# Key and value projections of the last batch moved from a stage of their own to beside the query projections and the first maxima

## The edit

The first 24 blocks (batches 0 to 2) are projected where they were. The 8 blocks of the last batch become 32 late products (per block two for the keys and two for the values), which alternate between the banks 0 and 1. Four of them stand behind the four query projections, 24 among the 43 score units ahead of the second pass (one after each of five units of every nine), and the last four behind the last unit. The late blocks' buffers lie in space that is used later: the inputs and one pair of parts in `kst[3]`, the other pair and the split keys in `pexp_all` (the exponentials' buffer), the unsplit keys in `o_grp`, half of the value staging in `vst[1]`. ScalarE therefore waits for all stores (`context_stored`) ahead of its first exponential, TensorE for the last copied values ahead of the first scores, and the queue issues the ones rows of `kst[3]` last. The split weights now live through the whole kernel, and `gateT` takes the place of the unsplit weights. The diff, cut to its core:

```diff
+            v_st_late = [sb("v_st_late", [P, H // GH, VC, GH * HV], F32, sc),
+                         vst[1][:, :, :].rearrange("p (g c) f -> p g c f", g=H // GH)]
+        room = kst[3][:, :, :].rearrange("p r n -> p (r n)").bitcast(F32)
+        cT_late = [room[:, 1024 * i:1024 * (i + 1)].rearrange("p (k n) -> p k n", k=KT) for i in range(3)]
+        def late_parts(area):
+            both = area.bitcast(F16).rearrange("p (i k n) -> p i k n", i=2, k=KT)
+            return [both[:, i] for i in range(2)]
+        c_part_late = [late_parts(room[:, 3072:4096]), late_parts(pexp_all[:, 0:1024])]
+        k_part_late = [pexp_all[:, 1024 + 512 * i:1536 + 512 * i].bitcast(F16).rearrange("p (i n) -> p i n", i=2)
+                       for i in range(NKP)]
+        o_room = o_grp[:, :, :, :, :].rearrange("p g q h d -> p (g q h d)")
+        k_f_late = [o_room[:, 512 * i:512 * (i + 1)] for i in range(3)]
...
+        EARLY = (B - 1) * NPB
+        LATE_JOBS = [(n, part, i) for n in range(EARLY, len(proj_blocks)) for part in ("k", "v") for i in range(2)]
+        LATE_BESIDE = {0: 1, 1: 1, 2: 1, 3: 1}
+        LATE_PERIOD, LATE_IN_PERIOD = 9, (1, 3, 4, 6, 8)
+        def cT_of(n):
+            return (cT_late if n >= EARLY else cT)[n % 3][:, :, :]
+        def c_parts(n):
+            return [ap[:, :, :] for ap in (c_part_late if n >= EARLY else c_part)[n % 2]]
+        def k_f_of(job):
+            return (k_f_late if job >= 2 * EARLY else k_f)[job % 3][:, :]
+        def k_parts(job):
+            return (k_part_late if job >= 2 * EARLY else k_part)[job % NKP]
+        def v_st_of(vb):
+            return (v_st_late if vb >= EARLY // 2 else v_st)[vb % 2]
+        def late_before(unit):
+            n = sum(LATE_BESIDE.values()) + sum(i % LATE_PERIOD in LATE_IN_PERIOD for i in range(unit))
+            return min(n, len(LATE_JOBS))
...
             sp.wait_ge(s_xz, 32)
+            load_block_of_context(EARLY)
             load_keys(0, 0)
             load_keys(0, 1)
             one_rows(0)
+            load_block_of_context(EARLY + 1)
+            load_block_of_context(EARLY + 2)
...
+            def late(n):
+                store_projection(n)
+                if n + 3 < len(proj_blocks):
+                    load_block_of_context(n + 3)
             one_rows(1)
             load_keys(1, 0)
             load_values(0)
+            late(EARLY)
             load_keys(1, 1)
+            late(EARLY + 1)
             load_keys(2, 0)
+            late(EARLY + 2)
             load_keys(2, 1)
+            late(EARLY + 3)
             load_queries(2)
             one_rows(2)
-            one_rows(3)
+            late(EARLY + 4)
+            late(EARLY + 5)
             sp.wait_ge(s_mxt, 1)
             max_rows(0)
+            late(EARLY + 6)
+            late(EARLY + 7)
+            context_stored(sp, len(proj_blocks))
+            one_rows(3)
...
-            for n in range(len(proj_blocks)):
-                c_hi, c_lo = c_part[n % 2]
+            for n in range(EARLY):
+                c_hi, c_lo = c_parts(n)
...
+            def late_job(j):
+                n, part, i = LATE_JOBS[j]
+                c_hi, c_lo = c_parts(n)
+                to = bank[j % 2]
+                if part == "k":
+                    if j >= 4:
+                        pe.wait_ge(s_ve, 2 * n - 1 + i)
+                    if i == 0:
+                        pe.wait_ge(s_clo, n + 1)
+                    for k in range(KT):
+                        for x_, (w, c_) in enumerate(((wkv_part[0], c_hi), (wkv_part[0], c_lo), (wkv_part[1], c_hi))):
+                            last = pe.matmul(to, w[:, k, i * P:(i + 1) * P], c_[:, k, :],
+                                             start=(k == 0 and x_ == 0), stop=(k == KT - 1 and x_ == 2))
+                    last.then_inc(s_kp, 1)
+                    return
+                pe.wait_ge(s_kf, 2 * (2 * n + i + 1))
+                for cc in range(2):
+                    t = 2 * i + cc
+                    o = to.rearrange("p (g c f) -> p c g f", g=H // GH, c=2)[:, cc]
+                    for k in range(KT):
+                        for x_, (c_, w) in enumerate(((c_hi, wkv_part[0]), (c_hi, wkv_part[1]), (c_lo, wkv_part[0]))):
+                            last = pe.matmul(o, c_[:, k, t * P:(t + 1) * P], w[:, k, D:2 * D],
+                                             start=(k == 0 and x_ == 0), stop=(k == KT - 1 and x_ == 2),
+                                             skip_group_check=True)
+                last.then_inc(s_vp, 1)
...
                     last.then_inc(s_qx, 1)
-            pe.wait_ge(s_qxl, 4)
+                    late_job(job)
...
-            for i in range(PAIRS):
-                first_pass(0, i)
-            for i in range(AHEAD):
-                first_pass(1, i)
+            units = [(0, i) for i in range(PAIRS)] + [(1, i) for i in range(AHEAD)]
+            for n, (g, i) in enumerate(units):
+                first_pass(g, i)
+                for j in range(late_before(n), late_before(n + 1)):
+                    late_job(j)
+            for j in range(late_before(len(units)), len(LATE_JOBS)):
+                late_job(j)
+            pe.wait_ge(s_qxl, 4)
+            pe.wait_ge(s_ve, 2 * len(proj_blocks))
...
+            def take_keys(job, src):
+                act.wait_ge(s_kp, job + 1)
+                if job >= 3:
+                    act.wait_ge(s_klo, job - 2)
+                if job >= NKP:
+                    act.wait_ge(s_kst[job % NKP], 32 * (job // NKP))
+                act.activation(k_f_of(job), src, ACT.Identity, bias=col("bk_x", job % 2), scale=1.0 / W_SCALE)\
+                    .then_inc(s_kf, 1)
+                act.activation(k_parts(job)[:, 0, :], src, ACT.Identity, bias=col("bk_x", job % 2),
+                               scale=1.0 / W_SCALE).then_inc(s_kf, 1)
+            def take_values(job, src):
+                vb, cc = divmod(2 * job, VC)
+                act.wait_ge(s_vp, job + 1)
+                if cc == 0 and vb >= 2:
+                    act.wait_ge(s_vst[vb % 2], 64 * (vb // 2))
+                dst = v_st_of(vb)[:, :, cc:cc + 2, :].rearrange("p g c (h d) -> p g (c h) d", d=HV)[:, :, :, 0:HD]
+                act.activation(dst, src.rearrange("p (g c d) -> p g c d", g=H // GH, d=HD), ACT.Copy,
+                               scale=1.0 / W_SCALE).then_inc(s_ve, 1)
...
+            def late_taken(j):
+                n, part, i = LATE_JOBS[j]
+                if part == "k" and i == 0 and n + 1 < len(proj_blocks):
+                    ctx_high(n + 1)
+                (take_keys if part == "k" else take_values)(2 * n + i, bank[j % 2])
             act_dev(act, norm3)
+            ctx_high(EARLY)
             act_turn(act, turn3)
+            act.wait_ge(s_vones, 4)
             for m in range(KT):
                 for half in range(2):
                     job = 2 * m + half
...
                         act.wait_ge(s_init4, NBK)
                         act.wait_ge(s_qxl, 1)
                         first_queries(act, 1)
+                    late_taken(job)
+            for j in range(4, len(LATE_JOBS)):
+                late_taken(j)
+            context_stored(act, len(proj_blocks))
...
+            def keys_low(job):
+                k_ = k_parts(job)
+                pool.wait_ge(s_kf, 2 * (job + 1))
+                if job >= NKP:
+                    pool.wait_ge(s_kst[job % NKP], 32 * (job // NKP))
+                pool.tensor_tensor(k_[:, 1, :], k_f_of(job), k_[:, 0, :], ALU.subtract).then_inc(s_klo, 1)
...
+            def late_low(jobs):
+                for n, part, i in jobs:
+                    if part == "k":
+                        if i == 0 and n + 1 < len(proj_blocks):
+                            ctx_low(n + 1)
+                        keys_low(2 * n + i)
+            ctx_low(EARLY)
+            late_low(LATE_JOBS[:late_before(PAIRS)])
...
+                if g == 0:
+                    late_low(LATE_JOBS[late_before(PAIRS):])
```

More of the change, by code:

```diff
@@ L118, in build @@
         gate_t = sb("gate_t", [P, T, ER + ES])
-        gateT = sb("gateT", [ER + ES, NTOK])
         wkv = sb("wkv", [P, KT, 2 * D])
+        gateT = wkv[0:ER + ES, :, :].rearrange("p k n -> p (k n)")
+        wkv_part = [sb(f"wkv_{part}", [P, KT, 2 * D], F16) for part in ("hi", "lo")]
         wqo_x = sb("wqo_x", [P, 2, KT, D])
@@ L384, in build @@
             c_part = [[sb(f"c_{part}{i}", [P, KT, 512], F16, sc) for part in ("hi", "lo")] for i in range(2)]
-            wkv_part = [sb(f"wkv_{part}", [P, KT, 2 * D], F16, sc) for part in ("hi", "lo")]
             k_f = [sb(f"k_f{i}", [P, 512], F32, sc) for i in range(3)]
@@ L709, in head_rows, with context_stored @@
             return slice(HALF * e, HALF * e + n)
-        def context_stored(eng):
+        def context_stored(eng, blocks=EARLY):
             for i in range(NKP):
-                eng.wait_ge(s_kst[i], 32 * len(range(i, 2 * len(proj_blocks), NKP)))
```

(44 more changed lines are left out.)

## The program it belongs to

```python
# ctx: (4, 4096, 256), x: (4, 256, 256), mask: (4, 4096); H = 16, HD = 16
kv = ctx @ Wkv + bkv               # keys and values, (4, 4096, 512)
q = layernorm(x) @ Wq + bq         # (4, 256, 256)
s = (q_h @ k_h.T) * HD ** -0.5     # per batch and head, masked columns out
x = x + (softmax(s) @ v_h, heads joined) @ Wo + bo
```

## Baseline

| | before |
|---|---|
| time, median of 3 runs | 1895.56 us (1893.94 to 1896.73) |
| span of the profiled execution | 1905.7 us |
| TensorE matmuls busy | 1652.7 us (87%) |
| VectorE busy | 1345.5 us (71%) |
| ScalarE busy | 1094.5 us (57%) |
| GpSimd busy | 276.3 us (14%) |
| DMA, mean rate | 103 GB/s |

### Profiler output for the unedited kernel

The page is one execution under the profiler, slowest core; times in us unless marked ns, Lnnn a source line. Parts: engine busy times, 40 slices in busy tenths (PEclk is TensorE's granted clock), DMA queues, the critical chain, the costliest instruction groups (busy, mean ns, idle before and its releaser), DMA issues.

```text
span 1905.7 us, 35069 instructions
## 1 busy us (share of the span) xinstructions
PE 1652.7 (87%) x14028; PEld 899.7 (47%) x14028; DVE 1345.5 (71%) x2072; ACT 1094.5 (57%) x1962; POOL 276.3 (14%) x248
## 2 busy tenths in 40 slices
PE   6988868999798999866999999999999678786877
PEld 4666655666567888521333333333333332462352
DVE  5333344380466898659999999999992588747768
ACT  4312112888644887312999999999999306421620
POOL 3323002898330000300000000000000000000000
PEclk9999979999898999965999999999999788897978
DMA  8224011999633765257334533543310081018000
GB/s 328 74 82 128 1 45 35 294 295 296 208 106 124 246 222 199 68 83 135 65 61 79 101 62 62 90 91 61 64 46 2 8 111 48 1 44 119 21 1 23
DMA packets 144751, 196.64 MB, mean 103 GB/s; under 512 B 34550, under 2 KB 109960, under 8 KB 140328
## 3 DMA queue, kind: packets, MB, share of 16 engines
q1 hardware_dynamic: 142668, 190.02, 38.6%
q0 software_dynamic: 1728, 4.33, 0.7%
q10 hardware_dynamic: 192, 0.05, 0.0%
HBM read 142.94 MB, written 51.00 MB: 102 GB/s over the span
## 4 chain that ended last, share of the span: by engine, by line
PE 43%; DVE 42%; issue 4%; POOL 4%; DMA 3%; ACT 3%; SPq 1%; another core or an unknown queue 1%; ACTq 0%; DVEq 0%; POOLq 0%
DVE mx_part L2247 28%; PE bank L1214 5%; PE pair L1256 5%; DVE mx L2366 3%; PE bank L1067 2%; PE pair L1182 2%; PE pair L1169 2%; PE bank L1358 2%; PE pair L1417 2%; POOL k_part L2604 2%; PE bank L1111 2%; PE bank L252 2%; PE pair L1576 2%; PE bank L310 2%; POOL c_lo L2591 1%
## 5 line engine op out<-in xcount | busy, mean ns | idle before, releaser
L1776 ACT ACTIVATE pexp_all<-bank 128x512 f32<-128x512 f32 x1024 | 551.9, 595 | 85.6 <-PE bank L1372 72.2
L2247 DVE TENSOR_REDUCE mx_part<-pair 128x2 f32<-128x1024 f32 x512 | 582.9, 1213 | 4.4 <-PE pair L1344 2.2
L1358 PE MATMUL bank<-pexp_all,vst 128*17 128x256 f32 x4096 | 321.3, 386 | 5.9 <-issue 5.9
L1344 PE MATMUL pair<-kst,qs 49*128 49x512 f16 x1024 | 209.8, 406 | 32.8 <-DVE mx_part L2247 28.4
L1372 PE MATMUL bank<-qs,kst 52*128 52x256 f16 x2048 | 203.0, 271 | 0.0
L1344 PEld LDWEIGHTS pair<-kst,qs 49*128 49x128 f16 x1024 | 50.3, 93 | 262.1 <-DVE mx_part L2247 215.8
L1372 PEld LDWEIGHTS bank<-qs,kst 52*128 52x128 f16 x2048 | 120.6, 95 | 56.8 <-ACT pexp_all L1776 18.4
L1794 ACT ACTIVATE pexp_all<-bank 128x512 f32<-128x512 f32 x128 | 67.6, 595 | 115.3 <-PE bank L1480 115.0
L1358 PEld LDWEIGHTS bank<-pexp_all,vst 128*17 128x17 f32 x4096 | 68.6, 95 | 114.4 <-issue 104.8
L1707 ACT ACTIVATE hid_f<-bank,b 128x256 f32<-128x256 f32 (+1 forms) x152 | 78.6, 519 | 49.8 <-PE bank L1214 34.1
L1256 PE MATMUL pair<-w_hi,hid_hi 128*128 128x256 f16 x368 | 101.1, 275 | 2.5 <-DVE w_lo L2069 1.4
(11 more groups left out here) (339 smaller groups left out, 3097.9 us busy)
## 6 DMA issues: line engine op xcount, KB each, us to landing
w_f<-in_w_all SPq DMA_DIRECT2D x34, 1024.0 KB, 5.7
kst<-k_scr SPq DMA_DIRECT2D x192, 128.0 KB
v_scr<-v_st SPq DMA_DIRECT2D x64, 272.0 KB, 3.2
vst<-v_scr SPq DMA_DIRECT2D x16, 1088.0 KB, 5.8
ctx_sb<-in_ctx SPq DMA_DIRECT2D x16, 1024.0 KB, 5.0
cT<-in_ctxT SPq DMA_DIRECT2D x32, 512.0 KB, 5.4
k_scr<-k_part SPq DMA_DIRECT2D x128, 128.0 KB, 3.5
x_slots<-zeros SPq DMA_DIRECT2D x1, 3840.0 KB, 21.1
```

The source lines that it names most:

```text
L1344: last = pe.matmul(pair[n % 2][:, e * 512:(e + 1) * 512], qs[g % NBK][rws, p, qt * P:(qt + 1) * P], kst[g % NBK][rws, p, kb * 512:(kb + 1) ...
L1358: last = pe.matmul(bank[3][32 * h:32 * h + HV, 0:S], vst[g % 2][:, c, h * HV:(h + 1) * HV], unit_exp[n % NUE][:, p * S:(p + 1) * S], start ...
L1776: act.activation(unit_exp[n % NUE], bank[SCORE_BANKS[n % 3]], ACT.Exp, scale=SCALE).then_inc(s_exp, 1)
L2247: dve.tensor_reduce(mx_part[:, :, 2 * p + qt, kb], pair[n % 2][:, :].rearrange("p (e k) -> p e k", e=2), X_AXIS, ALU.max).then_inc(s_mx, 1)
```

## Measured

New time over old: 0.9964, so close to no change.

The kernel takes 1888.32 us (median of 11 runs, 1881.14 to 1894.04) against 1895.56 us before (11 runs, 1888.5 to 1896.75). The ratio is 0.9964, 95% interval 0.9951 to 0.9977: faster by 0.4%, some 7 us, and not by 20.

What follows compares the result with a forecast made beforehand. The prediction took TensorE to bound the early stage, DMA close behind, and VectorE to pace the late one. 42 us gained less 22 us given back made -20 us: 1876 us, range 1861 to 1895.

Steps and rivals of the forecast that it cites:

- 22 us given back in the late one: Late stage, first unit to first exponential: charges of 4 us later start, 5 last products, 7 split/issue/landing, 6 slips.
- The early stage gives 42 us: Early stage, bound by TensorE: eight blocks fewer at 5.3 us each take 42 us off the path.
- VectorE paces the maxima, TensorE's work fits, and its clock comes up: Late stage: VectorE sets the pace; TensorE's 44 us fit within 49.7 us, denser work raising its clock from half.
- the way to the other side: Late stage: bursts broken by waits keep TensorE at half clock, first scores 59 us later, 1913 us; slower, chance 0.13.
- A start 4 us later: Start of the late stage: 4 us charged for a later start.
- A tail of 12 us, 5 for the last four products and 7 for split, issue and landing: Behind the last units: 5 us for four products, 7 for ScalarE, GpSimd, issue and landing of the last store.
- 6 us for slips, the DMA among them: Late stage: 6 us; DMA busy 32 us plus about 39 from moved blocks, some 50 more transfers of 0.6 us queued.

## Looking back

### Why the prediction was wrong in size and right in direction

Forecast were 1876 us, 42 us gained in the early stage and 22 us given back in the late one. The measured time was 1888.3 us. It was faster, as forecast, but by 7 us and not by 20.

**The main cause.** The late stage gave back 32 us by the medians (36 by the ratios), and 17 us of that was one wait: the load of the fourth late block's context was issued at 800.2 us, behind the stores of the query parts and then key and value loads that nothing needed yet, and landed at 810.6, though its place had been free since 766. For 17.1 us ScalarE stood at it, TensorE stood behind ScalarE, and VectorE idled for 15.8 us. With every late product kept but the late stores and five of the eight late context loads left out, the kernel took 1867.8 us, 20.5 us less than the change, and the 43 maxima ahead of the exponentials took 53.7 us instead of 70.8. With all transfers kept but the late ones put first in the queue it took 1876.9 us, 11.4 us less, and no such stall came, though the DMA was 0.97 to 1.06 busy for 30 us of the maxima.

**The early stage gives 42 us: right.** A kernel that never projects the last batch took 1855.9 us, 39.9 us under the kernel before by the medians and 43 by the ratio; in the traces the stage was 41 to 43 us shorter with the change.

**VectorE paces the maxima, TensorE's work fits, and its clock comes up: right.** Without the transfers TensorE's granted clock was 1.00 (2.4 GHz) through the whole stretch of the maxima, where before it had been 0.50 (1.2 GHz), and 24 products among the 43 units lengthened it only from 49.6 us to 53.7. So the way to the other side, TensorE left at half clock and 1913 us, did not happen. In the change itself the clock among the maxima fell in one place, to 0.61 from 798 to 816 us, where TensorE worked 3.6 us of 18: a consequence of the wait. The two late products right behind it took 2.7 us each instead of 1.4. The Trainium skill (TensorE: Matmul & The Clock Gate, HAM oscillation — how this bites in real kernels) describes the same pattern, a wait for a transfer after which the clock is low. By that rule the stall costs a little more than its own length, and the trace agrees: 2.6 us for these two products.

**A start 4 us later: about right.** From the last split expert weight to the first unit it took 67.4 us (717.1 to 784.5), against 64.8 with no late work (725.6 to 790.4), 2.6 us more.

**A tail of 12 us, 5 for the last four products and 7 for split, issue and landing: right in sum.** From the last of the 43 maxima to the first exponential it took 12.0 us (855.7 to 867.7), where before the change it had been 0.1 (893.2 to 893.3). The end of it was a store of values for which ScalarE waited 5.4 us, though its exponentials overwrite only the space of the keys and of the split context. Its two parts, 5 and 7, look the other way round: without the transfers the tail was 7.4 us, and with the last block left out it was still 5.1 us, since the eight small transfers of the maxima's rows (6.1 us of issuing) stand ahead of the last key stores.

**6 us for slips, the DMA among them: the step that failed.** The prediction added up how busy the DMA would be (32 + 39 = 71 us) and how many transfers the queue would issue, and took the sum as something that spreads over the stage. The 71 us were already more than the stage of about 68 us that it expected (49.7 + 5 + 7 + 6), part of them ahead of the stage; 66 us were measured in it (0.79 of 83.2). And it did not ask which transfer each late block waits for and what stands ahead of it. The gaps came to 17.1 us for the one load and 4.1 us of small ones (53.7 against 49.6), 21.2 us in place of 6. With them the account closes: 2.6 + 21.2 + 11.9 = 35.7 us given back, beside 32 to 36 measured.

The rule that would have helped is in the Trainium skill (DMA: Bandwidth & Descriptors, Rules for kernel authors): issue a DMA early and wait on it late. The trace agrees: the load, free to start at 766 us, was issued 34 us later, and 6.7 us after ScalarE had come to need it. The Trainium skill (DMA: Bandwidth & Descriptors, Queues, rings and completion order) says that on each DMA engine descriptors are consumed in ring order. The trace is in line with it: behind the key and value loads the load took 10.4 us to land, against 5.4 us in the early stage.

**What stays open.** In the best order tried the stage is still 11.3 us longer than without transfers (72.8 against 61.5 us). A wait of 4.5 us for the seventh block's context and the landing at the end are in it; how much of the rest another order would remove was not tried. The DMA had 66 us of busy time in the change's stage, more than those 61.5 us, and the best order brought it to 57 us by leaving eight key loads for later; so part of the 11.4 us gained may be the smaller load and not the order. Issuing only the loads of the fourth and fifth late context earlier (the fourth at 783 us, ahead of the query stores) gave 3.5 us by the medians and 6 by the ratios, with intervals that touch. ScalarE's wait was not cut down to the key stores alone.

### What to carry to other kernels

When work is moved beside another stage, cost its transfers one by one: for each, when its place becomes free, where it stands in the issuing queue, and what in front of it nobody needs yet. A sum of busy times says whether the work fits, and here it did on the engines (TensorE 57 us and VectorE 53 us of 83) and just about on the DMA (66 us); it says nothing of a load that waits 34 us in a queue. And where two streams share in-order engines, one late input of the guest stops the host as well: the score units had their keys, and VectorE stood for 15.8 us all the same.

### What the runs showed that was not expected

- Stages of the same kernel shift between executions by more than the 7 us of the change: the kernel before reached its first score unit at 842.9 and 834.3 us in two profiles, with early stages that ended at 493.6 and 500.5 us. The stage between first unit and first exponential was 50.4 and 50.2 us. The spans of the first two profiles alone would have credited the change with 24 us.
- A full DMA need not stop anything: 0.97 to 1.06 busy for 30 us with VectorE at 9.5 of 10 us in one order of the queue, 1.04 busy with VectorE at 2.4 of 18 us in the other.
- Removing one wait uncovered the next behind the same obstacle: with the fourth context loaded in time, 11.8 us went to waiting for the first late key stores, and of 17 us only 3.5 to 6 were gained.
